# Two graph-attention layers in one kernel: transposing three of four probability tiles without TensorE, and new orders at the ends

### What does this kernel compute?

```python
def layer(x, adj, Wq, Wk, Wv, Wo, bo, gamma, beta):
    Q, K, V = x @ Wq, x @ Wk, x @ Wv
    sc = jnp.einsum('bld,bmd->blm', Q, K) / 16        # sqrt(256)
    sc = jnp.where(adj == 0, -jnp.inf, sc)            # a row with no neighbour: all 0
    w = jax.nn.softmax(sc, axis=-1)
    out = jnp.einsum('blm,bmd->bld', w, V)
    return layer_norm(x + out @ Wo + bo, gamma, beta)
```

### What does the change do?

BY_BLOCKS grows from the 25 even items by ten odd ones (13, 17, ..., 49). Of the items by blocks, ten (12, 16, ..., 48) have their pt_lo made by VectorE instead of GpSimd. The transposed x_mid is read one slot later. x_bias gets a fourth buffer and is made one slot ahead from item 4 on. Item 11's first projection goes to the bank of pt, behind the scores of slot 9 instead of between their halves; x_lo of items 60, 61 and 63 is made at the start of its slot; the order of some loads, of C's splitting, and of the x_mid of six early and late items changes.

```diff
+    AHEAD = range(4, ITEMS)
+    QUICK = (0, 1, 2, 3, POS[0, B - 4], POS[0, B - 3])
+    BESIDE = PAIRED.start + 1
-    BY_BLOCKS = [k for k in range(8, 58) if k % 2 == 0]
+    BY_BLOCKS = [k for k in range(8, 58) if k % 2 == 0 or (k % 4 == 1 and 12 < k < 50)]
+    LOW_ON_DVE = [k for k in BY_BLOCKS if k % 4 == 0 and 12 <= k < 52]
...
     def block_slot(j):
-        return beta_slot(j) if prompt(j) else beta_slot(j) + 1
+        return beta_slot(j) if prompt(j) or j in QUICK else beta_slot(j) + 1
...
     def mid_read(k):
-        return [it for it in at(lambda j: max(block_slot(j), POS[1, ORDER[j][1]] - 7), k) if it.layer == 0]
+        return [it for it in at(lambda j: max(block_slot(j), POS[1, ORDER[j][1]] - 6), k) if it.layer == 0]
...
+    def wait_p_low(eng, dve_done, pool_done, n):
+        if n in LOW_ON_DVE:
+            eng.wait_ge(dve_done, lows_on_dve(n))
+        else:
+            eng.wait_ge(pool_done, lows_on_pool(n))
...
     def x_first(n, k):
-        return ORDER[n][0] == 0 or 14 <= n < 60 or n == PAIRED.stop
+        return ORDER[n][0] == 0 or n >= 14
...
-        x_bias = [sb(f"x_bias{i}", [P, LC, D]) for i in range(3)]
+        x_bias = [sb(f"x_bias{i}", [P, LC, D]) for i in range(4)]
...
     def h_bank(k):
+            if k == BESIDE:
+                return ps_pt[:]
...
 sync: loads at the start
+            load_next_xt(item(0))
             load_weight(1, "WvT", vo_loaded)
             load_weight(1, "Wo", vo_loaded)
+            load_adj(3)
             load_x(2)
-            load_adj(3)
+            load_next_xt(item(1))
...
 tensor: scores_and_values
-                    if k == PAIRED.start - 1 and c == 0:
-                        project_pair(item(PAIRED.start + 1), 1)
 tensor: turn
+                    if it.n == BESIDE - 2:
+                        wait_items(pe, h_lo_done, item(BESIDE))
 tensor: slot
-                if k == 3:
-                    combine_weights(1, 1)
                 if k > 0:
                     scores_and_values(it, k)
                 else:
                     first_values()
+                if k == 3:
+                    combine_weights(1, 1)
+                if k == PAIRED.start - 1:
+                    project_pair(item(BESIDE), 1)
...
 vector
+            def low_half_of_loaded_pt(it):
+                wait_items(dve, pt_hi_done, it)
+                nc.vector.tensor_tensor(by_block(pt_lo), of_blocks_2(p_mid[rank(it) % 2]), by_block(pt_hi).bitcast(F32),
+                                        ALU.subtract).then_inc(p_lo_dve_done, 1)
...
                 mask_scores(it, 0)
-                if k == PAIRED.start - 1:
-                    low_half_of_h(item(PAIRED.start + 1), PAIRED.start + 1)
+                for old in turned(k):
+                    if old.n in LOW_ON_DVE:
+                        low_half_of_loaded_pt(old)
                 for old in summed(k):
                     variance(old)
                 mask_scores(it, 1)
...
+                for mid in mid_blocks(k):
+                    if mid.n in QUICK:
+                        blocks_of_mid(mid)
                 if by_blocks(it):
                     blocks_of_prob(it)
                 low_half(it, v_hi_done, v_lo[it.n3][:], ps_sv[it.n2][:, :, 1, :], v_hi[it.n3][:], v_lo_done)
+                if k == 3:
+                    split_c(1)
+                if k == PAIRED.start - 1:
+                    low_half_of_h(item(BESIDE), BESIDE)
...
 gpsimd: bias_of_x
-                wait_items(pool, y_done, it, lag=3)
+                wait_items(pool, y_done, it, lag=4)
 gpsimd: slot
                 for old in turned(k):
-                    if by_blocks(old):
+                    if by_blocks(old) and old.n not in LOW_ON_DVE:
                         low_half_of_pt(old)
...
-                bias_of_x(it, k)
+                if k < AHEAD.start:
+                    bias_of_x(it, k)
...
                 for old in summed(k):
                     deviation(old)
+                if k + 1 in AHEAD:
+                    bias_of_x(item(k + 1), k)
```

More of the change, by code:

```diff
@@ L44, with __init__ @@
 class Item:
-    def __init__(self, layer, n, b, n2, n3, n8, b2, b4, b6, round, mask, out_due):
+    def __init__(self, layer, n, b, n2, n3, n4, n8, b2, b4, b6, round, mask, out_due):
         self.layer, self.n, self.b = layer, n, b
-        self.n2, self.n3, self.n8 = n2, n3, n8
+        self.n2, self.n3, self.n4, self.n8 = n2, n3, n4, n8
         self.b2, self.b4, self.b6, self.round = b2, b4, b6, round
@@ L87, in item @@
         return Item(layer, n=k, b=b, n2=k % 2, n8=k % 8, b4=b % 4,
-                    n3=k % 3, b2=b % 2, b6=b % 6, round=b // 4, mask=b % 8, out_due=b // 2 * DMA)
+                    n3=k % 3, n4=k % 4, b2=b % 2, b6=b % 6, round=b // 4, mask=b % 8, out_due=b // 2 * DMA)
     def wait_items(eng, sem, it, lag=0):
@@ L149, in rank, with lows_on_dve, lows_on_pool @@
         return BY_BLOCKS.index(it.n)
+    def lows_on_dve(n):
+        return sum(j <= n for j in LOW_ON_DVE)
+    def lows_on_pool(n):
+        return sum(j <= n for j in BY_BLOCKS) - lows_on_dve(n)
+    def wait_p_low(eng, dve_done, pool_done, n):
[3 more added lines that the diff above has]
+            eng.wait_ge(pool_done, lows_on_pool(n))
     def next_x(k):
@@ L278, in gnn_two_layers @@
         p_loaded = [sem(f"p_loaded{i}") for i in range(2)]
-        p_blocks_done, p_lo_done = sem("p_blocks_done"), sem("p_lo_done")
+        p_blocks_done, p_lo_done, p_lo_dve_done = (sem(n) for n in ("p_blocks_done", "p_lo_done", "p_lo_dve_done"))
         warm_set, ident_zero, ident_done, consts_done, gamma_done = (
@@ L376, in load_vectors, with load_next_xt @@
                     load(tile[l], weights[l, name].partition_broadcast(P), vec_loaded[l])
+            def load_next_xt(it):
+                wait_items(sp, xt_lo_done, it)
+                load(xt_in[it.b4], xt_rows[it.b + 4], xt_loaded[it.b4])
             load_weight(0, "WqT", qk_loaded)
@@ L403, in slot @@
                 it, old = item(k), item(k - 2)
-                if it.layer == 0 and ORDER[k][1] + 4 < B:
-                    wait_items(sp, xt_lo_done, it)
-                    load(xt_in[it.b4], xt_rows[it.b + 4], xt_loaded[it.b4])
+                if k > 1 and it.layer == 0 and ORDER[k][1] + 4 < B:
+                    load_next_xt(it)
                 if old is not None and old.layer == 0 and ORDER[k - 2][1] + 4 < B:
@@ L420, in slot @@
                     if r >= 2:
-                        sp.wait_ge(p_lo_done, r - 1)
+                        wait_p_low(sp, p_lo_dve_done, p_lo_done, BY_BLOCKS[r - 2])
                     sp.dma_start(p_bounce_in[r % 2], p_blocks[:]).then_inc(p_bounced[r % 2], DMA)
@@ L521, in project_pair @@
                 wait_items(pe, xt_lo_done, it, lag=r - 1)
-                wait_items(pe, h_lo_done, it, lag=1)
+                if it.n == BESIDE:
+                    pe.wait_ge(pt_lo_done, TURNS[BESIDE - 4])
+                else:
+                    wait_items(pe, h_lo_done, it, lag=2 if it.n == BESIDE + 1 else 1)
                 rows, first = slice(r * P, (r + 1) * P), it.n8 - r
@@ L526, in project_pair @@
                 for i, (a, xt, f) in enumerate(terms):
-                    last = nc.tensor.matmul(ps_h[:], a[it.layer][:, f, rows], xt[:, first:first + 2, f, :],
+                    last = nc.tensor.matmul(h_bank(it.n), a[it.layer][:, f, rows], xt[:, first:first + 2, f, :],
                                             start=(i == 0), stop=(i == len(terms) - 1))
@@ L612, in pt_ready @@
                 if by_blocks(it):
-                    pe.wait_ge(p_lo_done, rank(it) + 1)
+                    wait_p_low(pe, p_lo_dve_done, p_lo_done, it.n)
                 else:
@@ L703, in high_half_of_h @@
                 if k in PAIRED:
-                    high_half(it, h_psum, hc_hi[h_set(k)][:, it.n2, 0:2, :], ps_h[:], h_hi_done)
+                    high_half(it, h_psum, hc_hi[h_set(k)][:, it.n2, 0:2, :], h_bank(k), h_hi_done)
                 else:
@@ L772, in slot @@
                     split_a()
-                if k == 3:
-                    split_c(1)
                 for c in range(LC):
@@ L784, in slot @@
                     last = nc.scalar.activation(v_hi[it.n3][:, c, :], ps_sv[it.n2][:, c, 1, :], ACT.Copy)
-                    if k == PAIRED.start - 1 and c == 0:
-                        high_half_of_h(item(PAIRED.start + 1), PAIRED.start + 1)
                 last.then_inc(v_hi_done, 1)
+                if k == 3:
+                    split_c(1)
+                if k == PAIRED.start - 1:
+                    high_half_of_h(item(BESIDE), BESIDE)
                 if k == LAST:
@@ L838, in low_half_of_h @@
                 if k in PAIRED:
-                    low_half(it, h_hi_done, hc_lo[h_set(k)][:, it.n2, 0:2, :], ps_h[:],
+                    low_half(it, h_hi_done, hc_lo[h_set(k)][:, it.n2, 0:2, :], h_bank(k),
                              hc_hi[h_set(k)][:, it.n2, 0:2, :], h_lo_done)
@@ L900, in residual @@
```

(18 more changed lines are left out.)

### Where does the old version spend its time?

One profiled execution on the slowest core, in us unless ns is written; L12 is line 12 of the kernel. 1 busy time (PEld: TensorE's weight loads), 2 busy tenths in 40 slices (PEclk: granted clock), 3 DMA queues, 4 the chain that ended last, 5 costly groups with the idle time before them and its releaser, 6 DMA issues. The chain is left out here.

```text
span 407.7 us, 8347 instructions
## 1 busy us (share of the span) xinstructions
PE 389.1 (95%) x2206; PEld 339.8 (83%) x2206; DVE 343.9 (84%) x1229; ACT 318.2 (78%) x963; POOL 321.3 (79%) x286
## 2 busy tenths in 40 slices
PE   7989998899999999999999999999999999979992
PEld 7978997687888888888888888888888888868891
DVE  1548999798898979999898988899898998859897
ACT  3457768769988887879888897889888887858783
POOL 0636677788989888998989898998989898666682
PEclk9999999999999999999999999999999999989998
DMA  8983146455555646565656555566555352422122
GB/s 244 330 257 126 41 149 208 153 155 189 187 190 179 207 137 199 168 187 192 186 177 207 187 185 149 176 194 198 179 183 182 105 165 74 136 80 91 51 80 78
DMA packets 78975, 66.88 MB, mean 164 GB/s; under 512 B 6864, under 2 KB 71632, under 8 KB 78928
## 3 DMA queue, kind: packets, MB, share of 16 engines
q1 hardware_dynamic: 78928, 66.35, 51.6%
HBM read 42.99 MB, written 23.33 MB: 163 GB/s over the span
## 5 line engine op out<-in xcount | busy, mean ns | idle before, releaser
L777 ACT ACTIVATE prob<-ps_sv,neg_max 128x256 f32<-128x256 f32 x128 | 60.7, 474 | 53.7 <-DVE neg_max L886 53.6
L585 PE MATMUL ps_sv<-hc_hi,xt_lo 128*128 128x512 f32 x252 | 99.2, 394 | 0.0
L585 PE MATMUL ps_sv<-hc_lo,xt_hi 128*128 128x512 f32 x252 | 98.3, 390 | 0.0
L585 PE MATMUL ps_sv<-hc_hi,xt_hi 128*128 128x512 f32 x252 | 98.2, 390 | 0.0
L886 DVE CUSTOM_DVE_ANT_0 ps_sv<-ps_sv,mask 128x256 f32<-128x256 f32 x128 | 54.4, 426 | 17.2 <-PE ps_sv L585 17.0
L1039 POOL TENSOR_TENSOR xt_lo<-xt_in,xt_hi 128x512 fp32r<-128x512 f32 x31 | 40.4, 1303 | 32.1 <-ACT xt_hi L700 31.9
L738 ACT ACTIVATE normal<-centred,rstd 128x256 f32<-128x256 f32 x124 | 56.4, 509 | 5.6 <-POOL rstd L1083 5.6
L1036 POOL TENSOR_TENSOR xt_lo<-xt_mid,xt_hi 128x512 fp32r<-128x512 f32 x32 | 41.9, 1310 | 20.8 <-ACT xt_hi L696 20.8
L585 PEld LDWEIGHTS ps_sv<-hc_hi,xt_hi 128*128 128x128 f32 x252 | 47.4, 188 | 10.1
L585 PEld LDWEIGHTS ps_sv<-hc_hi,xt_lo 128*128 128x128 f32 x252 | 47.5, 189 | 9.8
L835 DVE TENSOR_TENSOR v_lo<-ps_sv,v_hi 128x512 fp32r<-128x512 f32 x64 | 43.2, 675 | 14.7 <-ACT v_hi L784 14.7
(11 more groups left out here) (157 smaller groups left out, 1127.4 us busy)
## 6 DMA issues: line engine op xcount, KB each, us to landing
xt_in<-in_x_t_dram SPq DMA_DIRECT2D x32, 256.0 KB, 3.2
adj_in<-in_adj_dram SPq DMA_DIRECT2D x32, 256.0 KB, 4.1
x_in<-in_x_dram SPq DMA_DIRECT2D x32, 256.0 KB, 3.9
bounce<-blocks SPq DMA_DIRECT2D x32, 256.0 KB, 3.1
xt_mid<-bounce SPq DMA_DIRECT2D x128, 64.0 KB, 2.1
out_dram<-x_out SPq DMA_DIRECT2D x30, 256.0 KB, 2.4
p_bounce<-p_blocks SPq DMA_DIRECT2D x25, 256.0 KB, 2.1
w_WvT<-p_bounce SPq DMA_DIRECT2D x52, 64.0 KB, 2.0
```

The lines of the kernel that those rows point to most:

```text
L585: last = nc.tensor.matmul(ps_sv[it.n2][:, c, :, :], u[:, f, rows], h_and_c(w, k, f), start=(i == 0), stop=(i == len(terms) - 1))
L777: last = nc.scalar.activation(prob[it.n2][:, c, :], ps_sv[it.n2][:, c, 0, :], ACT.Exp, scale=-1.0, bias=neg_max[it.n2][:, c:c + 1], accum_ ...
```

### How long did it take before?

| | before |
|---|---|
| median of 3 runs | 409.04 us |
| profiled execution, its own time | 409.53 us |
| its span | 407.7 us |
| TensorE busy | 389.1 us, 95% |
| VectorE busy | 343.9 us, 84% |
| ScalarE busy | 318.2 us, 78% |
| GpSimd busy | 321.3 us, 79% |
| transposes of prob by TensorE (L459) | 148 matmuls, four an item |
| prob blocks by VectorE (p_blocks) | 25, mean 705 ns |
| pt_lo by VectorE from ps_pt | 37, mean 672 ns |
| pt_lo by GpSimd from the loaded tile | 13 and 12, mean 1419 and 1293 ns |

### Did it help?

Change in run time: +0.82%.

The changed kernel takes 412.23 us (median of 13 runs, 409.55 to 416.67), the kernel before 408.83 us beside it (408.04 to 410.32). The ratio is 1.0082, with a 95% interval of 1.0061 to 1.0104: slower by about 3.4 us. The profiled execution took 411.7 us, its span is 409.9 us.

What follows compares the result with a forecast made beforehand. The prediction took TensorE to bound the middle and summed 409.0 - 4.5 (transposes) - 3.0 (ends) + 2.5 (pt_lo stalls) = 404.0 us, with 400.0 to 409.5 as the range.

Steps and rivals of the forecast that it cites:

- TensorE bounds the middle: Middle, 100 to 200 us: TensorE busy 99.86 of 100 us; only columns taken off it, or its own waits, can shorten time.
- a set of transposes costs it 0.45 us, 4.5 us for ten: Middle, TensorE: ten items taken off its transposes save about 0.45 us an item, 4.5 us in all.
- VectorE would rise to about 94% and GpSimd to 92%: Middle: VectorE rises from 88% to about 94%, GpSimd to about 92%; both still fit, with little slack.
- the ends give 3 us: Start and end: removing the longest hc_lo wait and most of a wait near the end gives 3 us.
- the new orders at the start: Start of the kernel: the reordered loads were counted as gaining nothing.
- The wait of 1.6 us for hc_lo: Ends: item 11's projection, with its own bank and behind the scores, should remove this longest hc_lo wait, 1.6 us.
- The wait of 2.4 us near the end: Near the end: the earlier x_lo of items 60 and 61 should remove most of this 2.4 us wait.
- the new pt_lo stalls TensorE by 0.5 us in half of the ten items, 2.5 us in all: Middle: VectorE's pt_lo behind the first mask stalls TensorE some 0.5 us; in half of ten items, 2.5 us back.
- The strongest way to the other side: Middle: VectorE, in order at 94%, falls behind; ten pt_lo stall TensorE 0.9 us each; some 412.5 us; slower 0.16.

Runs made afterwards that it cites:

- the ends alone: The changed kernel with the 25 items by blocks of the kernel before and every pt_lo of them on GpSimd: 404.79 us, ratio 0.9887 to the kernel before.

### Why was the prediction wrong?

The prediction said 404.0 us, faster by 5 us; the changed kernel takes 412.23 us, slower by 3.4 us (ratio 1.0082, 1.0061 to 1.0104).

The main cause of the outcome lies in the middle, the stretch of 40 slots to which the change adds the ten items by blocks. In ten of these slots TensorE waits for the pt_lo that VectorE now makes from the loaded tile, and these slots are 12.2 us longer in all, where the ten removed sets of transposes save 4.4 us. With the ten additional items by blocks and VectorE's ten pt_lo undone and the rest of the change kept, the kernel takes 404.79 us, 4.6 us faster than before; with them it takes 412.23 us. So these two parts lose 8.0 us, and with the 4.4 us that they were to save that is about 12 us of new waiting. The runs share it out, as far as the parts add up:

- 4.0 us are the making of layer 0's mask on VectorE. In ten slots it started 0.3 us into a GpSimd sum and then took 1.27 us instead of 0.41. TensorE's wait for the pt_lo behind it was 0.9 us in nine of these slots, and the slot 1.14 to 1.16 us longer. With a form of the mask that took 0.67 us whatever GpSimd did (it writes other values, so it only serves to measure), the waits fell from 9.6 to 5.0 us and the time to 408.7 us. In the changed kernel the mask starts 0.33 us later against TensorE than in the kernel before and in the one without the ten additional items (0.90 for 0.57 us behind the slot's first score matmul), and so within the sum. VectorE's additional block transpose of 0.70 us, in the slot before, is the likely reason; no run moved it alone.
- 2.5 us are the move of the ten pt_lo from GpSimd to VectorE: with that form of the mask and all pt_lo on GpSimd the time was 405.6 us. With the mask as it was the same move cost 2.4 us (410.9 for 412.2).
- The remaining 6 us or so are the 4.4 us that never came and 1.6 us more. With the ten pt_lo left out altogether (the averages then use the pt_lo of another item) and that form of the mask, the middle still took 23.11 us for four slots, where TensorE's work alone, without a wait, takes 22.60. ScalarE waited 11.1 us there for the tiles that come back from DRAM in block order (2.1 us before, with fewer such tiles), and TensorE in three slots for GpSimd, which makes the low half from them. That the way over DRAM is the cause is followed back in the trace for single waits; no run made that way shorter by itself, and none tells how much of it is the dearer form of the mask. This part stays open.

The Trainium skill says, in "SBUF — State Buffer", section "Who interferes with whom", that VectorE and GpSimd share one pair of SBUF ports as an exclusive lock. By that page a tensor_scalar in a two-port mode takes it, and whoever issues first keeps it for the whole instruction while the other is blocked; an instruction with two SBUF inputs contends with a GpSimd instruction that reads; and the form that also writes out its accumulator is exempt. The traces agree in their times: the mask, which came second, ended 0.27 us after the GpSimd sum; the accumulating form took 0.64 to 0.68 us in all 32 instructions; a pt_lo with both inputs in SBUF, put ahead of the mask, took 1.21 us for 0.68; in the kernel before GpSimd came second and took 1.48 us for 1.29. The ports and the mode themselves show in no trace.

Point by point:

- That TensorE bounds the middle, and that a set of transposes costs it 0.45 us, 4.5 us for ten: right as a cost. TensorE's slots without transposes take 5.54 us and with them 5.98, 0.44 us apart. As a gain of time it came in no run: the best kernel with the ten additional items took 405.6 us, the one without them 404.8 us.
- That VectorE would rise to about 94% and GpSimd to 92%, and that both still fit: VectorE came to 93.58, but in good part for another reason, as the making of the mask grew from a mean of 0.44 to 1.04 us between 100 and 300 us. GpSimd fell to 85.59; it does the same work in slots that are 3% longer, which by itself makes 86.4 of its 89.3. The busy share was taken for room. It does not say whether a result that TensorE needs at a fixed point of the slot is there, and a hold-up of one of these engines by the other is no idle time in it.
- That the ends give 3 us: too low, and for other reasons than given. The ends alone win 4.6 us. By VectorE's reciprocal for item 7 the changed kernel is 3.9 us ahead in the traces, which comes from the new orders at the start; the prediction gave them nothing. The wait of 1.6 us for hc_lo did go, but one slot later a new one of 2.7 us for a pt_lo of GpSimd has come. The wait of 2.4 us near the end went too; after item 51 the trace gains 1.9 us, of which about 1.7 is the stretch of lower clock that followed this wait in the profiled execution before (an estimate from 3.4 us at half the clock).
- That the new pt_lo stalls TensorE by 0.5 us in half of the ten items, 2.5 us in all: **this step failed.** The stall came in all ten, with 9.6 us of waits, and made their slots 12.2 us longer. The 0.5 us had been read in one slot of the kernel before, from the masking of scores at 210.84 us; in that slot no mask is made and none of the ten pt_lo falls, while all ten fall in slots that make a mask. The estimate had neither the mask's 1.27 us nor the 0.33 us by which VectorE comes later to it.
- The strongest way to the other side, ten stalls of 0.9 us and 412.5 us, met the size of the wait. That it met the time as well is luck, as two errors cancel: it took 9 us for the stalls, which were 12.2, and 1 us for the ends, which won 4.6. Its reason, a VectorE in order and nearly full that falls behind, was half of it: the hold-up of the mask was not in it.
- Not seen at all: that an item by blocks has its way over DRAM in two slots, and that taking transposes out shortens just these slots, from 11.52 to 11.08 us without waits.

### What carries over to other kernels?

When work is taken off the engine that bounds a loop, ask of each result that it needs when it is due and by which way it comes: shorter slots leave less time to a chain that does not get shorter with them. Before moving an elementwise operation between VectorE and GpSimd, look at which instructions of both engines have their operands in SBUF and where they fall against each other; a duration of three times the usual, as the 1.27 us for 0.41 here, was a hold-up and not work. Read the lateness of a moved instruction in a slot of the kind into which it moves. Judge the parts of a change in separate runs: here one part won 4.6 us and the other lost 8.0 us. Before a gain of a microsecond or two is read from two profiled executions, compare their granted clocks.

### What did the hardware show that was not expected?

- The making of a mask of 512 elements a partition took 0.41 us alone and 1.27 us when it started 0.30 us into a GpSimd sum of 1.30 us; the profile shows no idle time for it. Its accumulating form took 0.64 to 0.68 us and 0.08 us for the read of the accumulator, in every slot.
- The same held for a subtraction with two SBUF inputs: 0.68 us, and 1.21 us beside a GpSimd sum.
- A stall of 0.89 us made TensorE's slot 1.14 us longer; the first matmul behind it took 0.38 us for the usual 0.28 and the next started 0.23 us later instead of 0.12. In the kernel whose ten pt_lo were ahead of the mask, slots of 6.01 us (5.54 and 0.47) go with waits listed at 0.20 us, and slots of 6.52 us (5.98 and 0.54) with waits of 0.28 us.
- Waits of TensorE of 2.4 us and more were followed by a short stretch at the lower clock in some profiled executions and not in others: behind 2.4 us at 360 us in the kernel before and behind 2.5 us at 81 us in the one with the ends alone, not behind 2.7 us at 80 us in the changed one.
- Four loads of 64 KB from one queue, of the tiles in block order, took 1.73 to 1.87 us to issue in the changed kernel's middle, about 0.45 us each, together a third of a slot.
